# Fixed slots for VectorE's two-operand work in a graph attention kernel, with GpSimd held while they run

### What is the reference?

```python
h = x @ W.T                                   # x (8192, 256), W (256, 256)
src = h @ a1
dst = h @ a2
e = jax.nn.leaky_relu(src[:, None] + dst[None, :], negative_slope=0.2)
e = jnp.where(adj == 0, -9e15, e)             # adj (8192, 8192), int32
h_prime = jax.nn.softmax(e, axis=1) @ h
x = _layernorm(x + h_prime, axis=-1)          # eps 1e-5
```

### What does the change do?

VectorE takes over the low parts `x_lo` of batches 2 to 16. The `dst_vec` product of a batch moves from five blocks ahead to seven, and both operations get a fixed place in VectorE's order, behind the weights of a block and the sums of the block before it: the product in blocks 5, 9, 13 and so on, the low part in the last block of each batch. VectorE starts the low parts, and the products from batch 3 on, only when GpSimd has finished the `w_lo` of the block before, and GpSimd starts the block's own `w_lo` only when the operation is done. ScalarE's steps for a batch (sums, scaling, high part) move one block earlier.

```diff
-VEC_LO = (4, 8, 12, 15, 16)
+VEC_LO = tuple(range(2, 17))
+ALONE_FROM = 3
...
+        def x_dst_slot(b):
+
+            return {0: 2, 2: 3}.get(b) if b < QUAD else starts(b + 7)
+
+        def x_lo_slot(b):
+
+            m = starts(b + 1)
+            return m if m in VEC_LO else None
+
...
                 pool.wait_ge(hi_ready, r * BLOCKS + b + 1)
+
+                if r == 0 and x_dst_slot(b) is not None and x_dst_slot(b) >= ALONE_FROM:
+                    pool.wait_ge(x_dst_vec, VEC_DST.index(x_dst_slot(b)) + 1)
+                if x_lo_slot(b) is not None:
+                    wait_x_lo(pool, r, x_lo_slot(b))
...
-            halves = ((4, range(QUAD // 2)), (3, range(QUAD // 2, QUAD)))
-            return [(starts(b + ahead), half) for ahead, half in halves if b >= QUAD and starts(b + ahead)]
+            halves = ((5, range(QUAD // 2)), (4, range(QUAD // 2, QUAD)))
+            return [(starts(b + ahead), half) for ahead, half in halves if b >= 3 and starts(b + ahead)]
...
-                m = starts(b + 1) if b < QUAD else starts(b + 2)
+                m = starts(b + 1) if b < QUAD else starts(b + 3)
                 if m is not None:
                     act_scale_x(act, r, m)
-                m = starts(b + 1)
+                m = starts(b + 1) if b < QUAD else starts(b + 2)
                 if m is not None:
                     act_x_hi(act, r, m)
...
-                if starts(b) in VEC_LO:
-                    x_lo_part(dve, nc.vector, x_lo_vec, r, starts(b))
                 if b >= 1:
                     vec_sums(dve, r, b - 1)
-                m = 2 if b == 0 else starts(b + 5)
+
+                m = x_dst_slot(b)
                 if r == 0 and m is not None:
+                    if m >= ALONE_FROM:
+                        dve.wait_ge(lo_ready, b)
                     x_dst_product(dve, nc.vector, x_dst_vec, m)
+                m = x_lo_slot(b)
+                if m is not None:
+                    dve.wait_ge(lo_ready, r * BLOCKS + b)
+                    x_lo_part(dve, nc.vector, x_lo_vec, r, m)
```

### What does the profiler show before the change?

How to read it: one execution, slowest core, us unless ns; L and a number is a source line. 1 busy time by engine, 2 the same in 40 slices (tenths; PEclk the granted TensorE clock), 3 DMA queues, 4 the chain that set the end, 5 groups by cost and what they waited for, 6 DMA issues and landing times.

```text
span 243.4 us, 2852 instructions; the slowest of 8 cores (240.4 to 243.4 us)
## 1 busy us (share of the span) xinstructions
PE 207.9 (85%) x844; PEld 155.9 (64%) x844; DVE 218.9 (90%) x199; ACT 150.8 (62%) x326; POOL 199.3 (82%) x83
## 2 busy tenths in 40 slices
PE   4754979899997979799979898999899899999950
PEld 3513757678575858586748676775577685868840
DVE  0049999999999999999999999999999999999481
ACT  2064988493779484845885766738693945735460
POOL 0054999999799999997999999997999997977200
PEclk9999799999999999999999999999999999999996
DMA  3999999999989596734655564625573620000023
GB/s 78 261 357 323 325 328 334 320 345 317 329 232 297 212 295 226 231 112 129 215 174 175 170 177 143 201 86 166 182 231 111 194 71 3 0 0 0 3 86 98
DMA packets 14295, 45.87 MB, mean 188 GB/s; under 512 B 1856, under 2 KB 4416, under 8 KB 13376
## 3 DMA queue, kind: packets, MB, share of 16 engines
q1 hardware_dynamic: 14272, 45.62, 58.9%
HBM read 44.57 MB, written 1.05 MB: 187 GB/s over the span
## 4 chain that ended last, share of the span: by engine, by line
issue 40%; POOL 35%; PE 11%; DMA 5%; SPq 3%; DVE 3%; ACT 1%; POOLq 0%; DVEq 0%
POOL w_lo L345 34%; PE acc L691 9%; DMA adj_sb<-adj 5%; SPq L283 2%; POOL x_lo L264 1%; DVE res L588 1%; PE sum_ps L726 1%; PE row_ps L726 1%; PE sum_ps L742 1%; DVE bn L616 1%; DVE w L513 1%; SPq L287 0%; ACT res L478 0%; SPq L303 0%; ACT w_hi L433 0%
## 5 line engine op out<-in xcount | busy, mean ns | idle before, releaser
L345 POOL TENSOR_TENSOR w_lo<-w,w_hi 128x1024 fp32r<-128x1024 f32 x64 | 170.4, 2689 | 11.5 <-PE acc L691 6.4
L433 ACT CAST w_hi<-w 128x1024 fp32r<-128x1024 f32 x63 | 65.9, 1046 | 66.7 <-DVE w L513 65.3
L691 PE MATMUL acc<-w_hi,x_hi 128*128 128x512 f32 x256 | 71.9, 402 | 15.2 <-POOL x_lo L264 10.8
L548 DVE SCALAR_TENSOR_TENSOR sum_ps<-w,node_v,sum_ps 128x1024 f32<-128x1024 f32 x63 | 80.3, 1274 | 0.1
L513 DVE SCALAR_TENSOR_TENSOR w<-row_ps,node_q,adj_sb 128x1024 f32<-128x1024 f32 x63 | 80.1, 1272 | 0.0
L691 PE MATMUL acc<-w_lo,x_hi 128*128 128x512 f32 x256 | 72.1, 403 | 5.9 <-POOL w_lo L345 5.7
L691 PE MATMUL acc<-w_hi,x_lo 128*128 128x512 f32 x256 | 69.6, 394 | 0.0
L691 PEld LDWEIGHTS acc<-w_hi,x_hi 128*128 128x128 f32 x256 | 46.6, 189 | 32.7 <-POOL x_lo L264 15.1
L691 PEld LDWEIGHTS acc<-w_lo,x_hi 128*128 128x128 f32 x256 | 46.3, 189 | 25.1 <-POOL w_lo L345 16.7
L691 PEld LDWEIGHTS acc<-w_hi,x_lo 128*128 128x128 f32 x256 | 48.6, 190 | 10.6
L257 DVE TENSOR_TENSOR x_work<-x_sb,dst_vec 128x1024 f32<-128x1024 f32 (+1 forms) x16 | 43.4, 2712 | 2.1 <-DMA x_sb<-x 2.1
(11 more groups left out here) (54 smaller groups left out, 68.3 us busy)
## 6 DMA issues: line engine op xcount, KB each, us to landing
adj_sb<-adj SPq DMA_DIRECT2D x64, 512.0 KB, 4.9
x_sb<-x SPq DMA_DIRECT2D x7, 1024.0 KB, 11.0
rows_t<-x_rows_t SPq DMA_DIRECT2D x2, 512.0 KB, 9.7
x_sb<-x SPq DMA_DIRECT2D x2, 512.0 KB, 10.0
res<-x_rows SPq DMA_DIRECT2D x1, 1024.0 KB, 22.5
out<-res SPq DMA_DIRECT2D x4, 256.0 KB, 2.3
w_nat<-W SPq DMA_DIRECT2D x1, 256.0 KB, 2.8
w_t<-W_t SPq DMA_DIRECT2D x1, 256.0 KB, 19.8
```

What stands on the lines that cost most here:

```text
L345: nc.gpsimd.tensor_tensor(w_lo[:, b % RING, :], w[:, b % RING, :], w_hi[:, b % RING, :].bitcast(F32), ALU.subtract).then_inc(lo_ready, 1)
L433: nc.scalar.copy(w_hi[:, b % RING, :], w[:, b % RING, :]).then_inc(hi_ready, 1)
L548: made = nc.vector.scalar_tensor_tensor(sum_ps[:, :], w[:, b % RING, :], v, sum_ps[:, :], ALU.mult, ALU.add)
L691: last = nc.tensor.matmul(acc[:, h, f, :], x_part[:, b % X_RING, f * P:(f + 1) * P], w_part[:, b % RING, h * BANK:(h + 1) * BANK], start=( ...
```

### How long did it take before?

| From the page of the profiled execution | |
|---|---|
| time of the profiled execution, its span | 243.4 us (slowest of 8 cores; 240.4 to 243.4 us) |
| DVE (VectorE) busy | 218.9 us, 90% |
| PE (TensorE matmul) busy | 207.9 us, 85% |
| POOL (GpSimd) busy | 199.3 us, 82% |
| ACT (ScalarE) busy | 150.8 us, 62% |
| chain that ended last, largest known line | POOL `w_lo` L345, 34% of the span; "issue" 40% |
| `w_lo` L345, POOL | 64 operations, mean 2689 ns |
| `w_hi` L433, ACT | 63 operations, mean 1046 ns |
| `x_work<-x_sb,dst_vec` L257, DVE | 16 operations, mean 2712 ns |
| `x_lo` L264, POOL, DVE | 12 operations, mean 2202 ns; 5 operations, mean 2292 ns |
| mean granted TensorE clock, core 5 | 0.985 |

### What happened to the run time?

Run time went down by 1.5%.

The changed kernel takes 241.65 us (median of four runs, 241.09 to 242.4) against 245.14 us for the kernel before (with a fourth run of it): the ratio is 0.9849, with a 95% interval of 0.9824 to 0.9874. It is faster by 1.5%, a gain of 3.5 us where 8.6 us were forecast; the time lies just inside the upper end of the range of 232 to 242 us.

A forecast was written before the change was run, and what follows sets the result against it. GpSimd was taken as the limit: a batch falls from 12.78 to 12.1 us, saving about 0.65 us over some 14 batches, 9 us, less perhaps 0.5 us at the loop's ends. Predicted 236.5 us, range 232 to 242 us.

The forecast's parts named there:

- The direction: Whole kernel: faster by over 1% with chance 0.82, within 1% 0.12, slower by over 1% 0.06.
- the end of the collisions: In the loop, VectorE's product takes 1.21 us, not 3.33 us; the 1.0 us lost inside a `w_lo` becomes a pause.
- The step on what sets the pace: In the loop, GpSimd sets the pace at 12.78 us a batch; VectorE, at 11.8 us after the change, fits beside it.
- The handover: At each pause of GpSimd, two handovers cost an estimated 0.1 us, so a pause costs 1.3 us.
- The start: First batches of the loop: no separate cost reckoned; about 0.65 us saved a batch over some 14 batches, 9 us.
- The end: Ends of the loop, where TensorE works off its last blocks: they keep perhaps 0.5 us of the saving.
- The way to no gain that was named: Lockstep at VectorE's slots: 0.35 us more at each puts the batch back at 12.8 us, the time at 245 us.
- Products that wait for their `x`: In the lockstep case, a product that must also wait for its `x` makes the time 247 us.

### Why the gain came, and why it was less than half of the forecast

**The main cause.** The change gains because the low parts of `x` leave GpSimd and, at the same time, VectorE's operations with two operands in SBUF (the on-chip memory) move to places that then lie between two of GpSimd's operations. It needs both: with the low parts moved and nothing else the kernel took 245.91 us (ratio to the kernel before 1.002), with the new places and nothing else 245.49 us (1.0006), with the two together, without any standing still, 237.12 us (0.9659). At the new places alone the product of VectorE still met GpSimd's `w_lo` (2754 ns on average in the loop, 2756 ns before); with the two together it took 1219 ns. ScalarE's steps, which come a block earlier, and the products, which come two blocks earlier, belong to the new places in these runs and were not tried apart. The standing still, which gives the change its name, is no part of the gain. With it the kernel takes 241.65 us (0.9849), so it gives back more than half of what the other two parts bring. With the standing still and the new places, but the low parts divided as before, it was 248.56 us (1.0115), slower than before the change.

**What of the standing still costs.** It is VectorE's wait for GpSimd, in front of each of its operations at a fixed place (a slot). With that wait alone taken away, and GpSimd still standing until VectorE's operation was done, the time was 236.09 us (0.9619); taking GpSimd's wait away too brought no more (0.9659, and the two intervals overlap). The reverse, VectorE's wait kept and GpSimd's away, was not run. In the loop half a batch fell from 6.16 to 5.99 us: an operation that starts only on the semaphore (the signal) of GpSimd's `w_lo` leaves GpSimd idle for 1.39 us, one that has started already and is held by the running `w_lo` only for 1.22 us. At 0.17 us a slot, two slots a batch and 12.5 batches this is 4.3 us of the 5.6 us between the ratios, and the traces have the same 4.33 us from block 5 to block 55 (154.16 against 149.83 us).

**What went as forecast.** The direction, and the end of the collisions. Of the 8.6 us that were forecast, 3.5 us came. Before, a product that met a `w_lo` took 3.33 us and held the next `w_lo` up to 3.40 us; after, products and low parts in the loop take 1.23 us and `w_lo` 2.39 us. The Trainium skill, "SBUF — State Buffer", section "Who interferes with whom", says that a VectorE instruction with two SBUF inputs contends with a GpSimd instruction that reads SBUF, and that the order of issue decides who waits. The traces agree: with both waits away VectorE came first by 0.06 us, took 1.22 us, and the `w_lo` behind it took 3.43 instead of 2.36 us.

**The step on what sets the pace held only in part.** The forecast took GpSimd for the limit before the change, since the chain of waits runs through it. But VectorE had no idle time in the loop either. This is the stretch from 55 to 190 us before the change: its length, then the busy time of PE, PEld, DVE (VectorE), ACT and POOL (GpSimd), each with its number of instructions, and last the clock, the DMA share and GB/s:

```profile
55.00:190.00 135.00, 122.62 (x507) 92.42 (x505) 135.00 (x99) 90.09 (x199) 130.47 (x51) 1.00 0.63 200
```

The two engines held each other up and went at one pace. When GpSimd was freed of the low parts of ten more batches and nothing else was changed, nothing was gained; it then idled for 1.28 us a batch, and VectorE went on at 12.83 us a batch. Once the change is made, the forecast's picture fits: GpSimd's chain with its two pauses gives the batch, and VectorE has 0.16 us to spare at each slot. In the two fastest kernels, without both waits or without VectorE's, VectorE is busy for all of that stretch, takes 1.22 to 1.30 us for each of these operations, and the batch is down to 11.8 to 12.0 us. So this step does not explain the missing gain; the terms of the sum that follow do.

**The handover was mis-sized.** The forecast took 1.3 us for a pause of GpSimd, 1.21 us of VectorE's work and an estimated 0.1 us for the two handovers. The pause measured 1.39 us, so a batch takes 12.33 us instead of 12.12 us, which is 2.6 us over 12.5 batches. And the 12.78 us that the forecast read for a batch before, from one batch, was a little high as a mean: from block 5 to block 55 it was 158.34 / 12.5 = 12.67 us, 1.4 us less to gain. The loop saved 4.18 us there, not 8 us.

**The start was put at nothing, and this is the largest miss.** The forecast let its saving of 0.65 us a batch run over some 14 batches and reckoned no cost for the first slots. From block 1 to block 5 the changed kernel took 18.37 us where the kernel before took 14.02 us, so it lost 4.35 us. GpSimd stood for 1.50 us in block 2 behind VectorE's product, and for 4.72 us in block 3 behind the low part of batch 2: that slot waited 3.47 us for ScalarE's high part of the batch, which comes there behind a rounding of `w`, two sums and a scaling. Standing still less does not cure it: with both waits away the same stretch took 18.81 us, since VectorE's next `w` comes behind the slot in its order and GpSimd then waited 4.62 us for the rounding of that `w`. With that one low part given back to GpSimd the stretch took 16.96 us, 1.41 us less, and the kernel 240.55 us (0.9792, with 0.9749 to 0.9834, an interval that overlaps that of the full change). VectorE then waited 3.44 us at the slot of block 5. How the other 2.94 us divide among the early slots was not taken apart.

**The end came out better than forecast.** The forecast let the ends of the loop, where TensorE works off its last blocks, keep back 0.5 us of the saving. From block 55 on the changed kernel gained 3.75 us, where the forecast's 0.65 us a batch comes to 1.5 us over these nine blocks. TensorE ran through from 199.75 us to the end of its products, where before it waited three times for low parts; and at block 55 it was 8 matmuls further on than before, 1.8 us of its work. Why it was further on was not taken apart. The loss at the start and this gain nearly cancel (4.35 against 3.75 us); that the time still falls into the range of 232 to 242 us is luck.

**The way to no gain that was named** was a lockstep: a slot keeps VectorE from running ahead, so that the next `w` and its rounding must fit under one `w_lo`, and with 0.35 us more at each slot the gain would be gone. The extra was there, but small: 0.09 us at each slot, 0.2 us a batch. Products that wait for their `x`, the other price that was named, did not show: over the whole run they waited 2.0 us for it, 2.1 us before. The chain of `w` and its rounding did fit: GpSimd's two `w_lo` behind each slot follow each other without a gap (4.77 us).

### What carries over to other kernels?

When two engines exclude each other, look for the places in their orders where they meet between operations before adding a wait to force it; here the places, together with the move of the low parts, brought 3.4%, and the forced order gave back more than half. Where an order must be forced, try one wait before two: here GpSimd's wait alone cost nothing that the times show, and VectorE's wait on top of it 5.6 us. Read the limit from a run that frees one of the two engines, since both look busy while they hold each other up, and reckon the first few batches by themselves, where a fixed slot can come before its input.

### What did the runs show of the hardware?

A handover by semaphore from GpSimd to VectorE cost 0.17 us more than a hold by the running operation (a pause of 1.39 against 1.22 us), although the profile shows only 0.03 us between the end of `w_lo` at 98.62 - 1.39 = 97.23 us and VectorE's start at 97.26 us. An operation that started 0.21 us before the `w_lo` ended took only 0.08 us longer than an undisturbed one (1.30 against 1.22 us); that it does part of its start-up under the hold would explain both, but no run tested it. A `w_lo` that started 0.06 us behind VectorE's operation, when 1.16 of its 1.22 us were left, took 1.07 us longer than an undisturbed one. And with both waits away this race of 0.06 us came out the same way in slot after slot: VectorE's operations took 1219 ns on average from 55 to 190 us.
